# A graph layer's edge stage: ScalarE takes one square root a group earlier

### What does this kernel compute?

```
xn = layernorm(x)                                   # 6250 x 256
# message passing
e   = edge_attr @ W_edge + b_edge                   # 100000 x 128 @ 128 x 256
msg = relu(xn[src] + e)
agg = segment_sum(msg, dst)
...
# mix
q, k, v = split(xn @ Wqkv.T);  q = elu(q) + 1;  k = elu(k) + 1     # 8 heads of 32
kv = sum over nodes of k v;    z = 1 / (q . sum(k) + 1e-6)
t  = q kv z
x1 = layer_norm(t + xn, ln1_g, ln1_b)
h  = gelu(x1 @ W1.T + b1)
y  = h @ W2.T + b2
out = layer_norm(y + x1, ln2_g, ln2_b)
```

### What was edited?

The call of `root` for the second norm of the step before moves from group r = 1, slot 0 to group r = 0, slot 2, where the code of the query exponents follows it. The two `root` calls of a step keep their order, and the waits and counts in `root` and `norm` are as they were.

```diff
         k, r = divmod(g, MIX_EVERY)
-        if r == 1 and slot == 0 and 0 < k <= MIX_STEPS:
+        if r == 0 and slot == 2 and 0 < k <= MIX_STEPS:
             self.root(act, 2 * k)
         if k >= MIX_STEPS:
             return
```

### Where does the old version spend its time?

How to read it: one execution, slowest core, us unless ns; L and a number is a source line. 1 busy time by engine, 2 the same in 40 slices (tenths; PEclk the granted TensorE clock), 3 DMA queues, 4 the chain that set the end, 5 groups by cost and what they waited for, 6 DMA issues and landing times. The chain is left out here.

```text
span 3252.6 us, 32707 instructions
## 1 busy us (share of the span) xinstructions
PE 2142.2 (66%) x10351; PEld 1650.1 (51%) x10351; DVE 1570.8 (48%) x3491; ACT 864.6 (27%) x1356; POOL 1978.1 (61%) x1946
## 2 busy tenths in 40 slices
PE   5778988888888888669453666666666666640200
PEld 4667777777777778634342444444444444430200
DVE  4537777888888775461553222222222222221267
ACT  3434443444344334243121111112222222100000
POOL 2256776777677777500037777777777777777620
PEclk9989999999999999889556888888888888875555
DMA  7454454555454545301364122222222222221528
GB/s 165 145 174 150 135 154 150 154 154 158 146 155 150 155 140 167 108 23 57 124 187 119 34 54 44 54 41 52 40 52 43 54 40 52 40 41 18 158 85 286
DMA packets 265821, 346.10 MB, mean 106 GB/s; under 512 B 72778, under 2 KB 211935, under 8 KB 265395
## 3 DMA queue, kind: packets, MB, share of 16 engines
q1 hardware_dynamic: 122947, 176.24, 16.4%
q0 software_dynamic: 73536, 114.10, 15.9%
q10 hardware_dynamic: 69168, 53.61, 5.6%
HBM read 257.30 MB, written 86.48 MB: 106 GB/s over the span
## 5 line engine op out<-in xcount | busy, mean ns | idle before, releaser
L1727 POOL DMA_INDIRECT a_got<-table_d,order x1024 | 989.5, 966 | 318.6 <-issue 311.7
L1127 POOL DMA_INDIRECT e_xg<-xb_d,src_i x784 | 833.4, 1063 | 346.3 <-issue 252.6
L2132 PE MATMUL x_hp<-x_xT,x_w 128*128 128x448 f32 x896 | 396.0, 603 | 273.2 <-ACTq L2097 262.2
L1257 PE MATMUL e_pre<-e_w_edge,e_eaT 128*128 128x256 f32 x1568 | 412.8, 411 | 111.0 <-DVE e_msg L1187 107.6
L2142 PE MATMUL x_yp<-x_w,x_hT 128*128 128x256 f32 x1568 | 360.3, 391 | 110.5 <-DVE x_y L2167 108.5
L2132 PEld LDWEIGHTS x_hp<-x_xT,x_w 128*128 128x128 f32 x896 | 187.5, 214 | 474.7 <-ACTq L2097 296.9
L1261 PE MATMUL e_part<-e_hot,e_msg 128*128 128x128 f32 x3136 | 394.6, 277 | 31.6 <-ACT e_msg L1153 30.3
L1261 PEld LDWEIGHTS e_part<-e_hot,e_msg 128*128 128x128 f32 x3136 | 374.8, 192 | 44.8 <-ACT e_msg L1153 39.4
L1257 PEld LDWEIGHTS e_pre<-e_w_edge,e_eaT 128*128 128x128 f32 x1568 | 310.1, 207 | 168.4 <-issue 125.4
L2142 PEld LDWEIGHTS x_yp<-x_w,x_hT 128*128 128x128 f32 x1568 | 307.3, 197 | 166.9 <-DVE x_y L2167 111.3
L2167 DVE TENSOR_TENSOR x_y<-x_yp,x_b 128x256 f32<-128x256 f32 x196 | 82.6, 424 | 464.6 <-PE x_yp L2142 462.3
(11 more groups left out here) (360 smaller groups left out, 2698.0 us busy)
## 6 DMA issues: line engine op xcount, KB each, us to landing
e_ea<-edge_attr SPq DMA_DIRECT2D x97, 512.0 KB
y_d<-x_y ACTq DMA_DIRECT2D x28, 896.0 KB, 4.2
c_y<-y_d SPq DMA_DIRECT2D x28, 896.0 KB, 11.7
a_got<-table_d,order POOLq DMA_INDIRECT x1024
e_xg<-xb_d,src_i POOLq DMA_INDIRECT x784
sums_d<-a_scaled SPq DMA_DIRECT2D x32, 384.0 KB
xn_d<-n_xn SPq DMA_DIRECT2D x7, 896.0 KB, 8.1
xb_d<-n_xb SPq DMA_DIRECT2D x7, 896.0 KB, 6.9
```

The costliest lines, as they stand in the source:

```text
L1127: pool.indirect_dma_start(out=xg[g % 2][:, t, :], out_offset=None, in_=pg.xb_d, in_offset=bass.IndirectOffsetOnAxis(ap=pg.src_i[:, g, t:t ...
L1257: last = nc.tensor.matmul(pre[q // 2][:, q % 2 * 2 + t, :], eaT[g % 2][:, 2 * q + t, :], w_edge[:, :], start=True, stop=True)
L1727: pool.indirect_dma_start(out=got[k % 2][:, t, :], out_offset=None, in_=pg.table_d, in_offset=bass.IndirectOffsetOnAxis(ap=pg.order[:, k * ...
L2132: last = nc.tensor.matmul(hp[n % 4][:, :], w1[:, e, c, f * P:(f + 1) * P], xT[:, c, h * HN:(h + 1) * HN], start=(c == 0), stop=(c == KC - 1))
```

### How fast was the old version?

| | |
|---|---|
| Time, median of 3 runs | 3250.57 us (3250.07 to 3253.33) |
| Profiled execution: its time / its span | 3254.34 us / 3252.6 us |
| PE busy | 2142.2 us (66%) |
| PE weight loads busy | 1650.1 us (51%) |
| DVE busy | 1570.8 us (48%) |
| ACT busy | 864.6 us (27%) |
| POOL busy | 1978.1 us (61%) |
| One step of seven groups, 637 to 718 us, 81 us: PE / DVE / ACT / POOL busy | 71.39 / 64.12 / 32.92 / 57.40 us |

### What happened to the run time?

Change in run time: -1.8%.

The changed kernel took 3192.18 us (3190.42 to 3196.82, 4 runs); the kernel before took 3250.32 us (3248.14 to 3253.33, 4 runs) beside it. The ratio is 0.9823, with a 95% interval of 0.9806 to 0.984: 58.1 us less.

A forecast was written before the change was run, and what follows sets the result against it. The prediction took PE to set the pace where the change acts, held by DVE's late messages. It summed 11.5 steps x 6.4 us = 74 us, less 3 us of give-back, to 3179 us, range 3160 to 3206 us.

The forecast's parts named there:

- the exponents are not late: On ACT before the query exponents: Sqrt load, root and Exp load, 2.8 us, fit into 3.7 us of load and idle.
- the root comes before DVE asks: Second norm's root, moved after the load slot, ends near 643.5 us, before DVE asks at 644.8 us; its 8.61 us wait goes.
- gross gain: PE gains 4.7 us of wait and 1.7 us of slow matmuls, 6.4 us a step, 74 us over 11.5 steps.
- give-back: First norm's root, four groups on, needs its own 1.28 us load; DVE waits about 1 us, mostly absorbable; 3 us in all.

### Why was the prediction right, and where two of its terms were off?

**The main cause.** The kernel became 58.1 us faster (3250.32 to 3192.18 us) because DVE no longer stands for the second norm's root, 8.48 us as a mean and up to 9.2 us in each of eleven full steps of the mix layer. That wait had made the message additions of the next group late, and PE waited 5.15 us for them as a mean; after the change it does not wait there. With the root still taken early but DVE told of it only where it was taken before, the kernel took 3245.76 us, 53.6 us more than the changed one: that much is DVE's wait alone. The freed place on ACT counts too. That last kernel was still 36.3 us faster than the kernel before with a table load added ahead of the first norm's root (3282.04 us), which both have; most of it is a wait of DVE that is 2.6 us shorter, and in all 5.6 us are waits of PE for ACT's messages.

**Right: the exponents are not late.** The forecast was that Sqrt load, root and Exp load fit into the idle time ahead of the query exponents. They do: the exponential starts 0.87 us after the second load has ended, once PE has delivered, in all eleven steps.

**Right: the root comes before DVE asks.** It ends at 621.35 us and DVE's reciprocal starts at 622.05 us without a wait; in none of the eleven full steps does it wait. In that step the margin is 0.7 us, so the root could hardly come later.

**The gross gain was mis-sized.** The forecast took 6.4 us a step from one step: 4.70 us of wait and 1.7 us of slow matmuls. Two kernels show it with POOL's gathers cut to seven of eight, so that they do not hold it back: the kernel before, and the changed one with the Sqrt table of the first norm loaded earlier by a small extra square root, while ACT is idle. Between them a step falls from 83.8 to 75.4 us, by 8.4 us: PE idles 5.6 us less and is busy 2.7 us less. The wait is 5.15 us as a mean of the steps, not 4.70 us, and 0.5 us is PE's wait for ACT's messages, which the forecast left out. The first eight matmuls behind the wait took 3.64 us as a mean, 1.75 us above the usual 1.89 us, and the rest of the 2.7 us lies in the matmuls after them: behind the wait that ends at 325.83 us, where the eight took 3.75 us, the next four took 1.09 us, against 0.61 us elsewhere.

**The give-back was mis-sized, and this is the step that failed.** The forecast had the new load in front of the first norm's root cost about 1 us a step for DVE and be mostly absorbed by DVE's lead, 3 us in all. DVE waits 1.51 us there, in every step. Put alone into the kernel before, that load cost 28.8 us (3253.28 to 3282.04 us); hidden in ACT's idle time, with POOL's gathers cut to seven of eight, it gave 31.4 us back (3178.09 to 3146.73 us). Nothing absorbs it, because no lead of DVE was left: from the attention sums to the messages of group r = 5 DVE has no pause over 0.7 us in any of the eleven steps of the kernel before, and PE already waited 2.39 us for those messages. DVE's 1.51 us go through to PE, whose wait becomes 3.82 us. Some 2 us of DVE's stretch are sort operations, which could wait but stand ahead of the messages in program order (660.40 to 662.42 us in the changed kernel); no run moved them. Then PE's clock falls more often: the eight matmuls behind that wait took 3.75 us in nine of the eleven steps, where in the kernel before they took between 1.97 and 3.64 us. Windows of the changed kernel around one such wait (stretch, length, busy us by engine, PE's granted clock, DMA share, GB/s):

```profile
665.00:669.00 4.00, 3.31 (x8) 2.72 (x9) 3.96 (x6) 1.06 (x1) 3.09 (x4) 0.50 0.29 81
...
673.00:700.00 27.00, 25.52 (x158) 21.84 (x157) 20.74 (x31) 13.16 (x18) 21.50 (x19) 1.00 0.42 125
```

Behind 3.37 us of wait the granted clock was 0.50, the 1.2 GHz level, and from 673 us it was 1.00 again, 2.4 GHz. So a longer pause costs more than its length: with the load added to the kernel before, PE idled 15.6 us more in eleven steps and was also busy 12.3 us more with the same 4928 matmuls. The Trainium skill, page "TensorE: Matmul & The Clock Gate", section "What's actually happening", says that the gate's ratio follows how busy PE has been recently, and the trace agrees.

**Why the total still came out near.** The forecast was 74 us less 3 us, 71 us; the measured change is 58.1 us. Adding the load's own cost of 28.8 us, taken from another pair of kernels, gives a gross gain of 87 us as an estimate; eleven steps at 8.4 us would be 92 us. So the gain was forecast 13 to 18 us too small and the give-back 26 to 28 us too small, and the two errors cancel in part. That the time lay near the forecast is to that extent luck.

**What the forecast did not see: the next limit.** With that load moved into ACT's idle time and all eight gathers left in, the changed kernel took 3185.69 us, only 6.5 us less. That is 67.6 us under the 3253.28 us of the kernel before beside it, so even with nothing given back the change falls short of the 74 us of the forecast. POOL there issues a gather every 1.38 us, 77.4 us a step, and the step took 77.1 us. POOL hardly waits (16.9 us in all), while DVE's waits for gathered rows grew from 75.1 to 119.2 us. In the changed kernel, at 78.5 us, this does not bind yet: with a gather fewer its eleven steps take 863.1 us in place of 863.4 us.

**The price of a load.** The Trainium skill, page "ScalarE: Activation LUTs", section "What ACT_TABLE_LOAD costs", states 1283 ns for the load and about 1380 ns of drain beside it. The trace agrees on the load (1.28 us), but here the load starts 0.01 us after the end of the activation ahead of it and the root 1.30 us after the start of the load, so that nothing like the drain stands in the way; the measurement decides. The same page's section "Table sets: the hidden batching unit" advises to batch activations by set, and that bears on this change too: the old order took both roots between one Sqrt load and the Gelu load, the new one puts the exponents between the roots and pays a load for each.

### What carries over to other kernels?

When a function moves ahead on ScalarE, write down the order of tables over a whole period, find each new load, and ask at that place whether what waits for it has slack; a load that lands in front of a wait chain costs its length, and the slower clock of the matmuls behind the longer pause on top. Take the mean over all steps and not one of them, and look for the engine whose pace is next: here a further fix of 31 us showed only 6.5 us until one of POOL's eight gathers was left out.

### What did the runs show of the hardware that was not expected?

The clock after a pause isn't set by the length of the pause alone. Two steps of the kernel before, at the same place:

```profile
528.83 2.93 PE L1257 MATMUL e_pre<-e_w_edge,e_eaT 128*128 128x256 f32 x8 [1.94 <-DVE e_msg L1187]
...
775.69 1.97 PE L1257 MATMUL e_pre<-e_w_edge,e_eaT 128*128 128x256 f32 x8 [1.93 <-DVE e_msg L1187]
```

After 1.94 us of wait the eight matmuls took 2.93 us, after 1.93 us they took 1.97 us; the granted clock was 0.65 from 528.8 to 531.8 us and 1.00 from 775.7 to 777.7 us. After the 3.36 to 4.87 us of the changed kernel, nine of eleven took 3.75 us, twice the usual 1.89 us. So such a cost can be given as a sum over steps, not for a single one.
